# The modulation as a prologue of the transformer's program, and the causal mask as rows of the stacks

**Profile.** One profiled execution on the slowest core, in us unless ns is written; L12 is line 12 of the kernel. 1 busy time (PEld: TensorE's weight loads), 2 busy tenths in 40 slices (PEclk: granted clock), 3 DMA queues, 4 the chain that ended last, 5 costly groups with the idle time before them and its releaser, 6 DMA issues. The chain is left out here.

```text
span 3295.0 us, 84463 instructions
## 1 busy us (share of the span) xinstructions
PE 3060.1 (93%) x27396; PEld 1587.8 (48%) x27396; DVE 2627.5 (80%) x7097; ACT 2408.5 (73%) x4721; POOL 1699.6 (52%) x3097
## 2 busy tenths in 40 slices
PE   0289999999999999999999999999999985999999
PEld 0034444444444444444444444444444443777776
DVE  6278888888888888888888888888888843677776
ACT  0158888888888888888888888888888872333333
POOL 4346666666666666666666666666666541011010
PEclk9999999999999999999999999999999997999999
DMA  4323444444443344444444444344443312011110
GB/s 133 81 74 95 117 111 109 103 110 106 103 110 106 103 113 112 110 109 103 106 108 105 103 107 109 103 107 115 110 111 103 97 46 63 27 38 34 30 38 11
DMA packets 280569, 303.01 MB, mean 92 GB/s; under 512 B 46330, under 2 KB 242562, under 8 KB 280082
## 3 DMA queue, kind: packets, MB, share of 16 engines
q1 hardware_dynamic: 280170, 298.00, 34.7%
HBM read 219.49 MB, written 75.55 MB: 90 GB/s over the span
## 5 line engine op out<-in xcount | busy, mean ns | idle before, releaser
L536 DVE TENSOR_REDUCE nmax<-work 128x1 f32<-128x384 f32 (+3 forms) x2816 | 1646.1, 636 | 233.1 <-PE work L373 213.0
L446 ACT ACTIVATE probsT<-scoresT 128x512 f32<-128x512 f32 (+2 forms) x3072 | 1452.5, 529 | 302.3 <-PE scoresT L337 272.3
L353 PE MATMUL pv<-probsT,v_padded 128*32 128x512 f32 (+3 forms) x8192 | 739.9, 445 | 0.1
L614 POOL TENSOR_SCALAR_AFFINE_SELECT probsT<-probsT 128x512 f32<-128x512 f32 x1024 | 640.7, 626 | 0.0
L612 POOL TENSOR_TENSOR words<-words 1x1 f32<-1x1 f32 x1024 | 187.3, 183 | 727.3 <-ACT probsT L446 712.4
L337 PE MATMUL scoresT<-q_stack,k_stack 64*128 64x512 bf16 (+3 forms) x4096 | 539.7, 301 | 7.1 <-ACT probsT L446 6.7
L368 PE MATMUL work<-k_stack,q_stack 51*128 51x128 bf16 (+3 forms) x4096 | 513.2, 304 | 35.0 <-DVE nmax L536 22.6
L337 PEld LDWEIGHTS scoresT<-q_stack,k_stack 64*128 64x128 bf16 x4096 | 176.0, 94 | 417.6 <-ACT probsT L446 275.2
L368 PEld LDWEIGHTS work<-k_stack,q_stack 51*128 51x128 bf16 x4096 | 173.5, 94 | 391.3 <-issue 184.3
L373 PE MATMUL work<-k_mask,q_mask 64*128 64x128 bf16 (+2 forms) x2816 | 351.4, 244 | 0.0
L426 PE MATMUL work<-w_of,hT 128*128 128x128 f32 x2048 | 288.9, 284 | 2.6 <-ACT hT L499 1.3
(11 more groups left out here) (134 smaller groups left out, 3665.2 us busy)
## 6 DMA issues: line engine op xcount, KB each, us to landing
parts_dram<-parts SPq DMA_DIRECT2D x128, 384.0 KB, 3.3
w_of<-wof_dram SPq DMA_DIRECT2D x64, 707.0 KB, 4.4
q_stack<-parts_dram SPq DMA_DIRECT2D x256, 96.0 KB
k_stack<-parts_dram SPq DMA_DIRECT2D x256, 96.0 KB
x_ln<-residual_stream SPq DMA_DIRECT2D x64, 256.0 KB, 5.6
q_stack<-parts_dram SPq DMA_DIRECT2D x256, 64.0 KB
k_stack<-parts_dram SPq DMA_DIRECT2D x256, 64.0 KB
x_res<-residual_stream SPq DMA_DIRECT2D x64, 256.0 KB, 5.7
```

What stands on the lines that cost most here:

```text
L353: last = nc.tensor.matmul(PV[32 * a:32 * a + 32, j * P:T], Vp[p][:, j, 4 * r + a, :], PT[:, j, a, 0:T - j * P], start=(s in (0, 12)), stop ...
L446: nc.scalar.activation(to, scores, ACT.Exp).then_inc(exp_done, 1)
L536: nc.vector.tensor_reduce(nmax[:, o, ms[0]:ms[0] + count, e, i], work_bank("M", t, n, e)[:, 0:count * width].rearrange("p (m c) -> p m c", ...
L614: nc.gpsimd.affine_select(out=blk, in_=blk, pattern=[[0, 4], [1, P]], compare_op=ALU.is_ge, fill=0.0, base=0, channel_multiplier=-1).then_ ...
```

**Old kernel.**

| part | time |
|---|---|
| time, median of three runs | 3295.85 us |
| the profiled execution's own time | 3296.68 us |
| its span in the profile | 3295.0 us |
| TensorE busy, share of the span | 3060.1 us, 93% |
| VectorE busy | 2627.5 us, 80% |
| ScalarE busy | 2408.5 us, 73% |
| GpSimd busy | 1699.6 us, 52% |
| mask products, L373, 2816 of them | 351.4 us of TensorE |
| products of the maxima, L368, 4096 of them | 513.2 us of TensorE |
| products of the scores for the exponentials, L337, 4096 of them | 539.7 us of TensorE |

**Task.**

```python
mod = (_silu(L0_c) @ L0_wmod).reshape(L0_c.shape[0], 6, 1, -1)
sa, ca, ga, sb, cb, gb = (mod[:, 0], mod[:, 1], mod[:, 2], mod[:, 3], mod[:, 4], mod[:, 5])
...
h = _layernorm(x, axis=-1) * (1 + ca) + sa
x = x + ga * _L0_attn_ref(h, ...)      # four layers, below
h = _layernorm(x, axis=-1) * (1 + cb) + sb
x = x + gb * _L0_ffn_ref(h, ...)       # eight experts, the two best of each row

mask = build_mask(H, T)                # -inf above the diagonal, plus slope * distance
for i in range(L):
    xn = layer_norm(x, ln1_w[i], ln1_b[i])
    # mha: scores = q k / sqrt(8) + mask, softmax over the keys, times v, output projection
    x = x + mha(xn, mask, in_proj_w[i], in_proj_b[i], out_proj_w[i], out_proj_b[i])
    xn = layer_norm(x, ln2_w[i], ln2_b[i])
    h = jax.nn.gelu(xn @ ffn1_w[i].T + ffn1_b[i], approximate=False)
    x = x + (h @ ffn2_w[i].T + ffn2_b[i])
return layer_norm(x, final_w, final_b)
```

**Modification.** The modulation's program goes. Its work stands at the head of the transformer's program: three sequences ahead of the first iteration on VectorE and GpSimd, the others behind it; ScalarE subtracts the mean and scales, which VectorE did. The stacks' constants are loaded while it runs, and fewer of them. The mask product goes, too: eleven rows of the stacks now carry the mask, which makes 64 rows for the block on the diagonal, and each product that held the diagonal block and others is cut into two, for the maxima and for the exponentials. The rows of `QS` that carry the mask are rewritten twice in each step by DMA, with one form for the maxima and one for the exponentials. VectorE takes maxima of the diagonal blocks and of the blocks before them apart, and joins them with a minimum of the negated ones. `probsT` holds two groups of heads instead of one. The order of each engine is written anew (not shown).

```diff
-GROUPS = [(o, i, ms) for o in range(2)
-          for i, splits in ((0, [(0, 1, 2, 3)]), (1, [(0, 1), (2, 3)]), (2, [(0,), (1,), (2,), (3,)]), (3, [(0,), (1,), (2,), (3,)]))
-          for ms in splits]
...
+TILES = [(0, (0, 1, 2, 3), True), (1, (0, 1, 2, 3), True), (1, (0, 1, 2, 3), False), (2, (0, 1, 2, 3), True), (2, (0, 1), False), (2, (2, 3), False),
+         (3, (0, 1, 2, 3), True), (3, (0,), False), (3, (1,), False), (3, (2,), False), (3, (3,), False)]
+GROUPS = [(o, i, ms, diagonal) for o in range(2) for i, ms, diagonal in TILES]
...
+DEPTH = 3
+EARLY = 3
...
-        PT = sb("probsT", [P, 4, 4, T])
+        PT = [sb(f"probsT{j}", [P, 2, 4, T - j * P]) for j in range(TB)]
...
+            def modulate(b):
+                sp.wait_ge(h0_done, b + 1)
+                sp.dma_start(xs[b].rearrange("p (t d) -> p t d", d=D), h0[b % DEPTH][:, :, :]).then_inc(h_out[b % DEPTH], 16)
+                if b + DEPTH < NB:
+                    load(b + DEPTH)
+                    load_rows(b + DEPTH)
+
...
+            for b in range(DEPTH):
+                load(b)
+            sp.dma_start(ident[:, :], id_d).then_inc(const_in, 16)
+            sp.dma_start(identb[:, :], idb_d).then_inc(const_in, 16)
+            sp.wait_ge(mod_done, 1)
+            sp.dma_start(io["mod"], mod.rearrange("b c d -> b (c d)")).then_inc(mod_out, 16)
...
             for e in range(2):
                 top = HALF * e
                 for p in range(2):
-                    sp.dma_start(QS[p][top + M_ROW:top + MAX_ROWS, :, :], qc_d[2:5].rearrange("r (m e) t -> e r m t", e=2)[e]).then_inc(const_in, 16)
-                    sp.dma_start(KS[p][top + M_ROW:top + MAX_ROWS, :, :], kc_d[2:5].rearrange("r (m e) t -> e r m t", e=2)[e]).then_inc(const_in, 16)
-                    sp.dma_start(KS[p][top + MAX_ROWS:top + STEP_ROWS, :, :], kc_d[0:2].rearrange("r (m e) t -> e r m t", e=2)[e]).then_inc(const_in, 16)
-                    sp.dma_start(QS[p][top + STEP_ROWS:top + HALF, :, :], steps[:, 0, :, :]).then_inc(const_in, 16)
-                    sp.dma_start(KS[p][top + STEP_ROWS:top + HALF, :, :], steps[:, 1, :, :]).then_inc(const_in, 16)
-                sp.dma_start(q_mask[top:top + group - step, :], qc_d[step:group, 0, 0:P]).then_inc(const_in, 16)
-                sp.dma_start(k_mask[top:top + group - step, :, :], kc_d[step:group, 0:4, 0:P]).then_inc(const_in, 16)
-            sp.dma_start(ident[:, :], id_d).then_inc(const_in, 16)
-            sp.dma_start(identb[:, :], idb_d).then_inc(const_in, 16)
+                    sp.dma_start(QS[p][top + M_ROW:top + ALIBI_END, :, :], qc_d[2:5].rearrange("r (m e) t -> e r m t", e=2)[e]).then_inc(const_in, 16)
+                    sp.dma_start(KS[p][top + M_ROW:top + ALIBI_END, :, :], kc_d[2:5].rearrange("r (m e) t -> e r m t", e=2)[e]).then_inc(const_in, 16)
+                    sp.dma_start(KS[p][top + ALIBI_END:top + EXP_ROWS, :, :], kc_d[0:2].rearrange("r (m e) t -> e r m t", e=2)[e]).then_inc(const_in, 16)
+            sp.wait_ge(mod_out, 16)
+            for b in range(DEPTH):
+                load_rows(b)
+            sp.wait_ge(consts_init, 1)
+            sp.wait_ge(causal_init, 1)
+            sp.dma_start(q_rows[2:2 + CAUSAL_ROWS, :], causal_T[:, 0, :, :].rearrange("r b t -> r (b t)")).then_inc(const_in, 16)
+            for e in range(2):
+                for p in range(2):
+                    sp.dma_start(KS[p][HALF * e + EXP_ROWS:HALF * (e + 1), :, :], causal_rows(2, PAIRS)).then_inc(const_in, 16)
+            modulate(0)
...
                 elif head == "maxin":
+                    need(sp, score_ready, NSCORE * n + NSCORE // 2 * (i + 1))
+                    for e in range(2):
+                        sp.dma_start(QS[p][HALF * e + EXP_ROWS:HALF * (e + 1), 4 * i:4 * i + 4, :],
+                                     causal_rows(1, PAIRS // 2)).then_inc(max_in[i][p], 16)
...
+                        sp.dma_start(QS[p][HALF * e + ALIBI_END:HALF * (e + 1), ms, :],
+                                     q_rows[:, :].unsqueeze(1).to_broadcast([2 + CAUSAL_ROWS, PAIRS // 2, T])).then_inc(stack_in[i][p], 16)
...
+            def modulate_rest():
+                for b in range(1, NB):
+                    modulate(b)
+
+            run(SP_ORDER, one, modulate_rest)
...
+                        bank, at = EB[(2 * t + e) % EXP_BANKS], c * width
                         rows = slice(HALF * e, HALF * (e + 1))
-                        last = nc.tensor.matmul(EB[(2 * t + e) % EXP_BANKS][:, c * width:(c + 1) * width], KS[p][rows, m, j * P:(j + 1) * P],
-                                                QS[p][rows, m, j * P:T], start=True, stop=True)
+                        last = nc.tensor.matmul(bank[:, at:at + P], KS[p][rows, m, j * P:(j + 1) * P], QS[p][rows, m, j * P:(j + 1) * P],
+                                                start=True, stop=True)
+                        if width > P:
+                            rows = slice(HALF * e, HALF * e + EXP_ROWS)
+                            last = nc.tensor.matmul(bank[:, at + P:at + width], KS[p][rows, m, j * P:(j + 1) * P], QS[p][rows, m, (j + 1) * P:T],
+                                                    start=True, stop=True)
                         if v == vs[-1]:
...
             def maxima_pair(t, n):
-                o, i, ms = GROUPS[t]
-                p, width, count = n % 2, (i + 1) * P, len(ms)
+                o, i, ms, diagonal = GROUPS[t]
+                p, count = n % 2, len(ms)
+                keys = slice(i * P, (i + 1) * P) if diagonal else slice(0, i * P)
+                width = keys.stop - keys.start
                 if t % PER_OCTET == 0:
-                    landed(pe, stack_in[o], n, 12)
+                    landed(pe, stack_in[o], n, 14)
                 for e in range(2):
                     work_bank_free(pe, "M", t, n, e)
                 pair = [work_bank("M", t, n, e) for e in range(2)]
                 for c, m in enumerate(ms):
                     for e in range(2):
-                        rows = slice(HALF * e, HALF * e + MAX_ROWS)
-                        nc.tensor.matmul(pair[e][:, c * width:(c + 1) * width], QS[p][rows, 4 * o + m, i * P:width],
-                                         KS[p][rows, 4 * o + m, 0:width], start=(c == 0), stop=False, skip_group_check=True)
-                for e in range(2):
-                    rows = slice(HALF * e, HALF * (e + 1))
-                    diagonal = pair[e][:, 0:count * width].rearrange("p (c w) -> p c w", w=width)[:, :, i * P:width]
-                    nc.tensor.matmul(diagonal, q_mask[rows, :], k_mask[rows, 0:count, :],
-                                     start=False, stop=True, skip_group_check=True).then_inc(score_ready, 1)
+                        rows = slice(HALF * e, HALF * e + (HALF if diagonal else ALIBI_END))
+                        last = nc.tensor.matmul(pair[e][:, c * width:(c + 1) * width], QS[p][rows, 4 * o + m, i * P:(i + 1) * P],
+                                                KS[p][rows, 4 * o + m, keys], start=True, stop=True)
+                        if c == count - 1:
+                            last.then_inc(score_ready, 1)
...
+            def modulate(b):
+                u = b % DEPTH
+                act.wait_ge(nb0_done, b + 1)
+                if b >= DEPTH:
+                    act.wait_ge(h_out[u], 16 * (b // DEPTH))
+                for t in range(TB):
+                    last = nc.scalar.activation(h0[u][:, t, :], x0[u][:, t, :], ACT.Identity, bias=nb0[u][:, t:t + 1], scale=rs0[u][:, t:t + 1])
+                last.then_inc(xh0_done, 1)
...
-                need(act, pv_done, 16 * n + 4 * r + j + 1 - 4)
+                need(act, pv_done, 16 * n + 4 * r + j + 1 - 8)
...
+            for b in range(NB):
+                modulate(b)
             run(ACT_ORDER, one)
...
+            def scale(b):
+                u = b % DEPTH
+                dve.wait_ge(xh0_done, b + 1)
+                nc.vector.tensor_tensor(h0[u][:, :, :], h0[u][:, :, :], rows[u][:, 1:2, :].to_broadcast([P, TB, D]), ALU.mult).then_inc(scaled0, 1)
+
+            def modulate(b):
+                u = b % DEPTH
+                if b + 1 < NB:
+                    statistics(b + 1)
+                dve.wait_ge(pow0, b + 1)
+                nc.vector.scalar_tensor_tensor(out=nb0[u][:, :], in0=mv0[u][:, :, 0], scalar=-1.0, in1=rs0[u][:, :], op0=ALU.mult, op1=ALU.mult).then_inc(nb0_done, 1)
+                if b > 0:
+                    scale(b - 1)
+
+            def modulate_rest():
+                for b in range(EARLY, NB):
+                    modulate(b)
...
-                    o, i, ms = GROUPS[t]
-                    count, width = len(ms), (i + 1) * P
+                    o, i, ms, diagonal = GROUPS[t]
+                    count, width = len(ms), P if diagonal else i * P
+                    to = nmax[:, o, ms[0]:ms[0] + count, e, i] if diagonal else nmax_before[:, o, ms[0]:ms[0] + count, e, i - 1]
                     need(dve, score_ready, NSCORE * n + 2 * t + e + 1)
```

(155 more changed lines are left out.)

189 lines of the change are left out of this document (36 added, 153 removed).

**Predicted.** The prediction took TensorE to be the limit in the 64 steps. From 3296 us it took off some 100 us for the steps and 25 us for the time before them, giving 3171 us; it predicted 3170 us, between 3070 and 3270.

**After the run.** Change in run time: +0.67%.

The changed kernel takes 3320.12 us, median of four runs (3308.63 to 3322.43), where the kernel before took 3295.88 us beside it: 1.0067 times as long, with a 95% interval of 1.0043 to 1.009. It was the quickest of the four; the other three took 3319.6 to 3322.4 us, and where they lost the rest is not in the account.

A forecast was written before the change was run, and what follows sets the result against it.

The forecast's parts named there:

- 25 us earlier in the prologue: Before the transformer steps: constants and stores share the standardising time, so the steps were taken to start 25 us earlier.
- TensorE is the limit in the steps, and the mask products are worth 5.5 us each step: In the 64 steps: TensorE, busy 398.4 of 400 us, sets the pace; removing the mask products saves it 5.5 us a step.
- the discount: In the steps: of TensorE's 2.7 us a step only 1.6 was counted, as ScalarE and VectorE are at 88%.
- Cuts cost 2.8 us a step: In the steps' score products: cutting products in two, sixteen of each, twice, adds 2.8 us a step on TensorE.
- the rival: In the steps: short products cost 0.11 us for weight loads, cuts some 8 us a step, kernel near 3430 us; slower 0.11.

**Why the prediction was wrong.**

**The main cause.** The change was slower by 24 us (3320.12 against 3295.88 us) because two stretches that were not counted on gave back more than the steps gained. In the profiled execution the prologue started the steps 28.5 us later, the experts, with the same code, took 40.0 us longer, and the steps gained 55 us; the forecast had 25 us earlier, nothing and 100 us. Both costs are shown by runs: with VectorE's code moved by 24 small writes alone the changed kernel took 3277.7 us, with the prologue's order changed alone 3261.4, and with both 3224.0 us, 2.2% below the kernel before.

**"25 us earlier in the prologue": wrong sign.** The step said that constants and stores would share the time of the modulation, and named three buffers instead of four and ScalarE's 16 sequences as the drawback, but gave them no price. Their price was the larger part. VectorE's program order puts the statistics of sequence b+1 ahead of the scaling of b-1, and the load of b+2 waits for that scaling and for the shift and store behind it. So three buffers carry one sequence at a time, each a whole round of 8.8 us, and the 16 are standardised from 27.1 to 146.6 us, where it was 19.7 to 73.8 before. With scaling ahead of the statistics a sequence took 4.9 us, and the first step started at 103.0 us, 22 us earlier than before the change. The forecast of 25 us was about what the idea is worth in the right order.

**The experts: a missing term.** The forecast had no term for code that the change doesn't touch. The changed kernel's trace has five waits of together 33.2 us ahead of the first instruction of VectorE's loop, for nothing but the issue, one at each jump back. TensorE stood for 23.8 us because of them, and after each its granted clock fell from 1.00 to 0.50, the 1.2 GHz level; by an estimate from 34 us of work at that level this cost the other 17 us or so. Twenty-four writes ahead of it, which only move the code, brought the experts from 557.1 to 517.7 us, and 100 writes put into the kernel before, with nothing of the change, brought them from 517.1 to 547.8 us. That the instructions are fetched anew at each jump is inferred: the queue that brings them had 187 packets before, 219 after and 195 with the 24 writes. The Trainium skill, "Runtime: NRT & Kernel Launch", section "Instruction fetch mechanics", states that a taken branch whose target is outside the pages held forces a fetch before execution goes on; the trace agrees, with waits of up to 6.8 us at the jumps. Which places in the code are good was not tried beyond these two shifts.

**"TensorE is the limit in the steps, and the mask products are worth 5.5 us each step": wrong.** The step took TensorE's 398.4 busy us of 400 for a limit and the groups' busy times for prices, came to 2.7 us less a step, and counted on 1.6. Measured are 0.87 us (38.80 to 37.93), 55 us in all instead of 100. Two things were wrong in it. The price was: busy times of groups overlap, and counted from each mask product's start to the start of the next product, in the 42 steps between 500 and 2200 us of the trace before, the mask products held TensorE for 2.75 us a step and not 5.5. And the limit was: with the mask products alone taken away, and nothing put in their place, a step fell by only 0.77 us, and the other products stood further apart for most of the rest. TensorE showed 387.4 of 400 us busy even so, since a product counts as busy up to an end that is modelled, and this fills gaps in which TensorE stands waiting. So the discount should have been far larger. The changed kernel's waits from 1000 to 1400 us (us in total, times, longest) show who waits:

```profile
...
PEld scoresT L420 <- ACT probsT L544: 32.3, 81, 0.8
...
ACT probsT L544 <- PE scoresT L424: 29.9, 97, 0.9
```

TensorE's weight loads wait for ScalarE's exponentials to free a bank (a part of the memory that products land in), and ScalarE waits for TensorE's scores. It was so before the change, with 40.8 and 39.3 us. That this exchange is what sets the step is argued from these waits, and no run here tested it. VectorE is a candidate, too: without the mask products, TensorE stood idle for 9.2 of 400 us ahead of the maxima's 384-column products, and 8.9 of these ended with VectorE's reading of the maxima. The waits for the stacks' rows, which now come with two more loads for each half of the heads, rose from 5.6 to 25.9 us between 500 and 2200 us; what that is worth was not measured either.

**"Cuts cost 2.8 us a step": too high, as far as the trace shows.** The sum comes out with unrounded busy times (0.045 us for each of the two dearer cuts), but busy times are not prices. By busy time the exponentials' scores rose from 539.7 to 796.4 us, 4.0 us a step, where the forecast had 1.4 for them; that is half of what the rival had, by which a short product costs 0.11 us since its weights must be loaded, the cuts cost 8 us a step and the kernel ends at 3430 us. But the 4.0 and the 0.11 us come from the count: two short products between others are under way for 0.22 or 0.23 us. Counted from start to start in the same way as above, waits included, the exponentials' scores went from 6.5 to 6.0 us a step and the maxima from 4.5 to 5.9, which makes 0.9 us in all. And the step with all cuts (37.93 us) is no longer than that of the kernel before without mask products (38.03 us). The new order and the second group of heads in `probsT` came with the cuts and were not tried apart, so the cuts' own cost stays open. The rival's 3430 us did not come about.

**What to carry to other kernels.**

A busy share near 100% on an engine whose ends are modelled doesn't price what is taken away, and the busy times of groups that overlap add up to more than the engine's; count from start to start, look for who waits for whom, or take the work out once and time it. In a software pipeline count the work items that are under way by the order of the instructions, not by the buffers: the load of an item can start only after whatever frees its buffer in program order. When a change makes the code of an engine longer or shorter, compare the stretches it doesn't touch, too, and look at the first instruction of each loop for waits on its own issue.

**What the runs showed of the hardware that was not expected.**

A loop on VectorE may cost up to 6.8 us at each jump back or nothing, by its place in the code alone: 24 instructions ahead of it made the difference of 42 us in one kernel, and 100 that of 28 us in another. In the changed kernel such a wait cost TensorE twice: it stood idle for 4.6 to 4.9 us at each, and then worked on at a granted clock of 0.50, where the same loop without the waits kept 1.00.
